# Query and key units ahead of the values, last value tiles between the first scores, and the second head pair's loads after the first pair's arrival

## The edit

In both batches the first three units carry no value tiles between them, units 3 to 7 carry two each, tiles 10 and 11 follow, and tiles 12 to 15 are placed between the score tiles 0, 1 and 2 (they stood before score tile 0 and between 0 and 1). The lists of ScalarE and VectorE follow that order; in the second batch the routing entries move by one unit. SyncE's list issues the four loads of the second head pair only after the four of the first have arrived.

```diff
--- before.py
+++ after.py
@@ -308,7 +308,7 @@
             return V[:, t, half * 512:(half + 1) * 512]
 
 
-        VALUES = ((0,), (1,), (2,), (3,), (4, 5), (6, 7), (8, 9), (10, 11))
+        VALUES = ((), (), (), (0, 1), (2, 3), (4, 5), (6, 7), (8, 9))
 
         def slot_bank(u):
             return 2 * (u % HPB % SLOTS)
@@ -396,6 +396,7 @@
             if b == 0:
                 sp.wait_ge(s_sum[0], 2 * HT)
             load_pair(sp, b * NP)
+            sp.wait_ge(s_pair[0], 16 * PAIR_DMAS * (b * NP // 2 + 1))
             load_pair(sp, b * NP + 1)
             for n in range(b * UPB + 4, (b + 1) * UPB):
                 stage_unit(sp, n)
@@ -678,13 +679,15 @@
                 queries(u)
                 for v in VALUES[u]:
                     values(v)
+            values(10)
+            values(11)
+            pe.wait_ge(s_qklo, UPB)
+            scores(0, [0])
             values(12)
             values(13)
-            pe.wait_ge(s_qklo, UPB)
-            scores(0, [0])
+            scores(0, [1])
             values(14)
             values(15)
-            scores(0, [1])
             pe.wait_ge(s_va, VPB // 2)
             pe.wait_ge(s_vd, VPB // 2)
             scores(0, [2])
@@ -702,19 +705,21 @@
                 queries(UPB + u)
                 for v in VALUES[u]:
                     values(VPB + v)
-                if u == 4:
+                if u == 5:
                     for g in range(2):
                         forward(2, g)
-                if u == 5:
+                if u == 6:
                     logits(2)
+            values(VPB + 10)
+            values(VPB + 11)
+            pe.wait_ge(s_qklo, 2 * UPB)
+            scores(1, [HPB])
             values(VPB + 12)
             values(VPB + 13)
             rank(2)
-            pe.wait_ge(s_qklo, 2 * UPB)
-            scores(1, [HPB])
+            scores(1, [HPB + 1])
             values(VPB + 14)
             values(VPB + 15)
-            scores(1, [HPB + 1])
             pe.wait_ge(s_va, VPB)
             pe.wait_ge(s_vd, VPB)
             pe.wait_ge(r_rk, 3)
@@ -870,16 +875,18 @@
                             values(b * VPB + v)
 
             project(0, range(UPB))
+            values(10)
             values(12)
             values(14)
             loop(0, 0)
 
             for g in range(2):
                 turned(1, g)
-            project(1, range(5))
+            project(1, range(6))
             forward(2, 0)
             forward(2, 1)
-            project(1, range(5, UPB))
+            project(1, range(6, UPB))
+            values(VPB + 10)
             values(VPB + 12)
             values(VPB + 14)
             exps(HPB)
@@ -1200,11 +1207,13 @@
                             values(b * VPB + v)
 
             project(0, range(UPB))
-            values(13)
+            values(11)
             wait_scattered(dve, STAGE)
             maxima(0)
+            values(13)
+            maxima(1)
             values(15)
-            loop(0, 1)
+            loop(0, 2)
 
             for g in range(2):
                 norm_statistics(1, g)
@@ -1215,14 +1224,15 @@
             for g in range(2):
                 residual(2, g)
                 route_statistics(2, g)
-            project(1, range(6))
+            project(1, range(7))
             route_pick(2)
-            project(1, (6, 7))
+            project(1, (7,))
+            values(VPB + 11)
+            maxima(HPB)
             values(VPB + 13)
             rank_copy(2)
-            maxima(HPB)
+            maxima(HPB + 1)
             values(VPB + 15)
-            maxima(HPB + 1)
             maxima(HPB + 2)
             loop(1, 3)
```

## The program it belongs to

```python
def _L0_attn_ref(x, query_proj, key_proj, value_proj, output_proj):
    q = jnp.einsum('bnd,hkd->bnhk', x, query_proj)
    k = jnp.einsum('bnd,hkd->bnhk', x, key_proj)
    v = jnp.einsum('bnd,hvd->bnhv', x, value_proj)
    sim = jnp.einsum('bnkh,bmhk->bnhm', q, k)
    attn = jax.nn.softmax(sim * scale, axis=1)
    o = jnp.einsum('bnhm,bmhv->bnhv', attn, v)
    return jnp.einsum('bnhv,dhv->bnd', o, output_proj)
...
x = x + 0.5 * _L0_ffn_ref(_layernorm(x, axis=-1), ...)
x = x + _L0_attn_ref(_layernorm(x, axis=-1), ...)
x = x + 0.5 * _L0_ffn_ref(_layernorm(x, axis=-1), ...)
```

## Where the time went without the edit

| what | value |
|---|---|
| median of 3 runs | 666.88 us (664.79 to 667.93) |
| profiled execution, its own time | 668.36 us |
| its span | 666.6 us |
| TensorE busy | 616.4 us (92%) |
| VectorE busy | 500.5 us (75%) |
| ScalarE busy | 474.3 us (71%) |
| GpSimd busy | 244.6 us (37%) |
| first score matmul of batch 0, of batch 1 | 155.16 us, 360.94 us |
| first product matmul of batch 0, of batch 1 | 162.87 us, 368.66 us |

### Its profile

One profiled execution on the slowest core, in us unless ns is written; L12 is line 12 of the kernel. 1 busy time (PEld: TensorE's weight loads), 2 busy tenths in 40 slices (PEclk: granted clock), 3 DMA queues, 4 the chain that ended last, 5 costly groups with the idle time before them and its releaser, 6 DMA issues.

```text
span 666.6 us, 12122 instructions
## 1 busy us (share of the span) xinstructions
PE 616.4 (92%) x3697; PEld 372.1 (56%) x3697; DVE 500.5 (75%) x1187; ACT 474.3 (71%) x804; POOL 244.6 (37%) x370
## 2 busy tenths in 40 slices
PE   7559999998999999999998999999999997999990
PEld 6439999984333333333686233333333397999990
DVE  6615557757999999999567899999999723654663
ACT  3307666656899999999334789999999823566651
POOL 4577755620255111111250125521111101477761
PEclk8669999998999999999999799999999997999996
DMA  7835403038961221100037413311210250013423
GB/s 235 333 108 173 125 19 94 26 140 270 196 120 37 63 64 63 64 3 1 1 127 252 158 64 92 92 35 38 64 63 1 73 146 1 30 51 106 129 67 95
DMA packets 53073, 63.68 MB, mean 96 GB/s; under 512 B 6749, under 2 KB 37862, under 8 KB 52756
## 3 DMA queue, kind: packets, MB, share of 16 engines
q1 hardware_dynamic: 48020, 54.47, 27.8%
q0 software_dynamic: 4992, 8.45, 3.9%
HBM read 38.94 MB, written 25.77 MB: 97 GB/s over the span
## 4 chain that ended last, share of the span: by engine, by line
PE 83%; DVE 6%; DMA 4%; issue 3%; POOL 2%; ACT 1%; SPq 0%; DVEq 0%; POOLq 0%; ACTq 0%
PE ps L621 35%; PE ps L609 13%; PE ps L532 12%; PE ps L519 11%; PE ps L640 4%; PE ps L473 2%; DVE ef L1143 1%; PE ps L505 1%; POOL slots L1294 1%; DMA xs<-slots 1%; PE ps L648 1%; PE ps L594 1%; DMA ks<-qk_parts 1%; DMA slots<-xa,spos 1%; PE ps L481 1%
## 5 line engine op out<-in xcount | busy, mean ns | idle before, releaser
L1143 DVE TENSOR_SCALAR_CACHE_REDUCE ef<-ps 128x1024 f32<-128x1024 f32 x256 | 306.9, 1214 | 11.0 <-PE ps L609 5.3
L834 ACT ACTIVATE ef<-ef,nmax 128x1024 f32<-128x1024 f32 x256 | 294.0, 1149 | 14.5 <-DVE ef L1143 8.3
L621 PE MATMUL ps<-ef,vs 128*64 128x512 f32 x1024 | 250.4, 611 | 0.2
L1327 POOL TENSOR_TENSOR vs<-V,rsum 128x128 f32<-128x128 f32 x128 | 50.9, 398 | 274.5 <-DVE rsum L1149 274.5
L621 PEld LDWEIGHTS ps<-ef,vs 128*64 128x64 f32 x1024 | 63.6, 137 | 122.8 <-issue 109.6
L1302 POOL DMA_INDIRECT picked<-ysb,xs x92 | 90.1, 979 | 63.9 <-DVE ysb L1089 49.9
L609 PE MATMUL ps<-qs,ks 64*128 64x512 f32 x512 | 100.3, 451 | 5.9 <-DVE ef L1143 4.5
L1076 DVE TENSOR_TENSOR pre<-ps,bias 128x512 f32<-128x512 f32 x92 | 63.4, 690 | 56.0 <-PE ps L519 50.3
L785 ACT ACTIVATE gel<-pre 128x512 f32<-128x512 f32 x92 | 57.8, 628 | 63.3 <-DVE pre L1076 63.2
L609 PEld LDWEIGHTS ps<-qs,ks 64*128 64x128 f32 x512 | 40.7, 187 | 110.9 <-DVE ef L1143 105.1
L519 PE MATMUL ps<-xT,wt 128*128 128x128 f32 x736 | 98.7, 278 | 1.0 <-ACT wt L777 0.9
(11 more groups left out here) (112 smaller groups left out, 414.4 us busy)
## 6 DMA issues: line engine op xcount, KB each, us to landing
e<-in_w SPq DMA_DIRECT2D x4, 2048.0 KB, 8.7
qs<-qk_parts SPq DMA_DIRECT2D x32, 256.0 KB
ks<-qk_parts SPq DMA_DIRECT2D x32, 256.0 KB
xs<-slots SPq DMA_DIRECT2D x20, 258.0 KB, 4.6
yl<-picked SPq DMA_DIRECT2D x16, 256.0 KB, 3.8
qk_parts<-sthi SPq DMA_DIRECT2D x16, 256.0 KB, 3.9
qk_parts<-stlo SPq DMA_DIRECT2D x16, 256.0 KB, 4.9
slots<-blanks SPq DMA_DIRECT2D x2, 1483.5 KB, 11.1
```

Of the source, the lines that this page charges most:

```text
L621: last = nc.tensor.matmul(bank(6 + half)[x * VD:(x + 1) * VD, :], vs[:, t % VRING, x * VD:(x + 1) * VD], ef[:, (2 * t + x) % ERING, half * ...
L834: nc.scalar.activation(ef[:, c, :], ef[:, c, :], ACT.Exp, scale=-1.0, bias=nmax[:, c:c + 1], accum_out=esum[:, c:c + 1]).then_inc(s_exp, 1)
L1143: nc.vector.tensor_scalar(ef[:, c, :], bank(slot_bank(u), 2), -1.0, None, ALU.mult, ALU.min, accum_out=nmax[:, c:c + 1]).then_inc(s_max, 1)
```

## Timing with the edit

Change in run time: +0.79%.

| what | before | after |
|---|---|---|
| median | 665.88 us (664.79 to 667.93, 6 runs) | 671.75 us (669.14 to 673.12, 6 runs) |
| ratio, 95% interval | | 1.0079 (1.0054 to 1.0103) |
| profiled execution, its span | 668.36 us, 666.6 us | 671.62 us, 669.8 us |
| TensorE busy | 616.4 us | 616.5 us |

The change makes the kernel slower by 0.8%, outside the forecast range. Work is the same on every engine; time was added as waits and as matmuls at half clock. The medians differ by 5.9 us, the ratio makes it 5.3 us (0.0079 of 666 us), and the profiled pair shows 3.2 us: the profiled execution of before (668.36 us) was longer than all six timed ones.

The account below looks back on a forecast made before the run. Each batch's chain from first projection to first products was taken to decide, the rest only shifting. Batch 0's gain of 0.0 to 0.7 us and batch 1's 0.5 us loss nearly cancel: 666.4 us, range 664.0 to 668.4.

Parts of the forecast that it names:

- issuing the units faster: Batch 0, first four units: faster issue shortens little, since the stores already keep the DMA engines full; 0.2 us.
- score tile 0 of batch 0: Start of batch 0's scores: moves from 155.16 to about 153.5 us, a gain of 1.7 us.
- the gain from holding back the second pair's loads: Batch 0, first pair's loads: holding back the second pair takes 1.5 us off their 4.95 us to landing.
- most of the head start was to be handed back: Batch 0: most of the 1.7 us gain at score tile 0 is lost before VectorE's later passes.
- the balance of batch 0: Batch 0, end of the score passes: 161.65 against 161.67 us, the batch gaining 0.0 to 0.7 us.
- the interlock: Batch 0: pass 0, copy 13, pass 1, copy 15 precede score tile 2; copy 15 ends 4.9 us after tile 0 starts.
- The second: batch 1: Batch 1: score tile 0 comes 2.4 us earlier, copy 15 ends about 0.7 us later, some 0.5 us lost.
- the routing: Batch 1, value copies: the route pick behind unit 6 makes TensorE wait for copy 9 as long as before, 1.19 us.
- the clock dip at the loop's start unchanged: Start of the attention loop: the drop in TensorE's clock stays as it was, adding nothing to the sum.
- The lean to a small gain: Whole kernel: within about 0.2 us either way, leaning to gain because early passes let ScalarE's exponentials start early.
- The rival of the prediction: Both batches: early start carries through to the products, 1.7 + 2.4 us, giving 662.8 us; chance 0.17 of over 0.5% faster.

## Review

### Why the prediction was wrong

The main cause of the measured loss is the new placement of the last value tiles between the first score tiles. Alone it made the kernel slower by 0.91% (0.68% to 1.15%), as much as the whole change (0.79%, 0.54% to 1.03%). It delays VectorE's passes over the score tiles (pass n is the one over score tile n), which pace the start of the attention loop, because they now alternate with VectorE's copies of value tiles 13 and 15 and wait for TensorE between them. In the profiles the way from score tile 0 to the first product matmul grew from 7.71 to 9.70 us in batch 0 and from 7.72 to 10.59 us in batch 1, while score tile 0 itself came only 1.06 and 1.65 us sooner. It is not the only cause: with the last value tiles at their old places and the rest of the change kept, the kernel still took 669.43 us (ratio 1.0043).

- Right: the stores of the first four units are bound by the DMA engines, so issuing the units faster gives next to nothing. They moved at 387 GB/s with a share of 1.00, and the last arrived 9.19 us after the projections began, as before (9.17 us). The Trainium skill ("DMA: Bandwidth & Descriptors", Specifications) puts a core's share of HBM at about 358 GB/s and the fabric's ceiling at 435; the trace's 383 to 387 GB/s lies above the first and below the second, and the measured rate decides.
- Right by luck: score tile 0 of batch 0 was forecast for about 153.5 us and began at 153.65. The projections had begun 0.45 us sooner in that execution; measured from their start the gain was 1.06 us, not 1.7. The term that was too large is the gain from holding back the second pair's loads, 1.5 us: the first pair's last transfer took 3.87 us instead of 4.95, and 3.83 us in one execution without any held-back load.
- Right: most of the head start was to be handed back because VectorE must do pass 0, copy 13, pass 1, copy 15 before score tile 2 may be written. The trace has that order, and 0.88 us between copy 15 and pass 2 (forecast 0.9).
- The step that failed first: the balance of batch 0, the head start against the interlock (copies 13 and 15 between VectorE's passes, and score tile 2 behind copy 15). The prediction summed to a gain of 0.0 to 0.7 us; its own times, 161.65 against 161.67 us, give only the 0.0. Measured from the projections' start, the head start was 0.64 us smaller, and copy 15 ended 5.24 us after score tile 0 began, not 4.9. Pass 3 began at 160.92 us, 0.5 us later than before, though the stage had begun 0.45 us sooner. The first product was 0.93 us late relative to the projections.
- The second: batch 1. Forecast were score tile 0 2.4 us sooner and 0.5 us lost; measured 1.65 us sooner and 1.22 us lost. Copy 15 ended 1.5 us later, measured from the projections' start, not 0.7. The term that the sum left at nothing is the routing: its logits matmuls stand one unit later in TensorE's list and started 11.94 us after the projections' start instead of 10.87. VectorE's route pick and the value copies behind it moved by the same 1.07 us. With nothing changed but the units packed ahead of the values, the logits matmuls started 0.92 us later, the first product came 0.92 us later, and the kernel took 668.34 us against 666.51 us (ratio 1.0028). One more unit ahead of the logits is 0.68 us; ScalarE's waits for the stores before it may refill a staging buffer (1.83 us at their longest) were followed by only one wait of TensorE for a copy of ScalarE's in that stretch, 0.27 us. No run moved the routing alone. With the last value tiles alone moved, the first product of batch 1 came only 0.16 us later.
- The third: "the clock dip at the loop's start unchanged". Before, half clock lasted 3.4 us in batch 0; after, 6.8 us, and that loop took 1.35 us more. TensorE was busy for 0.94 us before and 0.77 us after in the stretch of 2 us in which it fell. The Trainium skill ("TensorE: Matmul & The Clock Gate", What's actually happening) says that the clock has only two levels and follows how busy the engine has been, and that the same kernel varies from run to run in it. The rows here agree: granted clock 1.00 and 0.50, a value between them only in a stretch with a switch, and half clock for 6.8 us or for 17.1 us per batch in profiles of closely related kernels. By idle matmuls in the waits the changed kernel fell from 671.75 to 669.41 us and the kernel before from 666.27 to 664.31 us, so this is a cost that both have. The distance between the two shrank by about a quarter, with half clock still there for 10.2 us in batch 1 of the filled changed kernel. By the mean granted clock of all recorded executions, an estimate, some 1.6 of 5.2 us go with the clock.
- Not seen: holding back the second pair's loads also holds back what stands behind them in SyncE's list, two 1.48 MB fills and then the third pair's loads. With the loads held back alone TensorE waited 2.7 us for the third pair in the loop and the kernel took 667.68 us (ratio 1.0022, not distinguishable from 1). With held-back loads and early units, and the last value tiles at their old places, the wait was 5.1 us and the ratio 1.0043. In the change as made there is no such wait: its first product of batch 0 comes 24.87 us after the projections' start, against 22.43 us with the loads held back alone. Without the held-back loads its ratio stayed at 1.0077. The Trainium skill ("DMA: Bandwidth & Descriptors", Queues, rings and completion order) says that each DMA engine takes the descriptors of one issuing engine's queue in the order of the ring. The trace agrees as far as it goes: the third pair's last load took 9.99 and 11.36 us to arrive behind the fills, 3.87 us in batch 0's first pair.
- The lean to a small gain, 666.4 us where the prediction's own terms added up to slightly more than before, had no term behind it: that the early passes let the exponentials start early did not bring the first product forward in either batch.
- The rival of the prediction, that the early score tiles carry through to the products (662.8 us), is refuted: with the last value tiles alone moved, score tile 0 of batch 1 came 2.7 us sooner and the first product 0.16 us later.

What stays open: the parts do not add up. Alone they cost 0.91%, 0.28% and 0.22%, together 0.79%. That the late third pair disappears behind the later loop start is seen in the traces and would act in that direction; its size is not shown. Also, with the last value tiles moved in batch 0 only the loss was 0.35%, so by subtraction batch 1 holds the larger part of 0.91%; the one profile with both batches moved shows it in batch 0 (3.27 us) and not in batch 1 (0.16 us). That profile had half clock ahead of batch 0's score tile 1; a single execution does not tell where the median loses. So it is shown that the placement costs the time, and not how its cost divides between waits at full clock and longer half clock. Freeing score tile 2 from copy 15 took 1.0 and 1.3 us out of the way from tile 0 to the first product, but its ratio (1.0054, 1.0024 to 1.0084) does not separate from the change's.

### What to carry to other kernels

Starting a chain's first link earlier is worth nothing if the work displaced is put between its next links: find the engine that paces the stretch (here VectorE, 1.15 us a pass) and keep other work, and dependences on it, out of its sequence. Here the place ahead of score tile 0, where that engine waits for the transfer of the first pair anyway, was the cheaper one for the last value tiles. When entries are moved, follow also the other chain that passes through the same lists: here a unit ahead of the routing moved the whole routing with it. A wait put into an in-order issuing queue delays everything behind it, so follow the list to the next deadline, two stages on, before calling it harmless.

### What the runs showed of the hardware

TensorE's clock fell to half during stretches of many short waits, and what that costs depends on where it falls. With the last value tiles between the score tiles, the way from score tile 0 to the first product took 9.2 and 9.3 us in batch 0 of two executions at full clock (one of them with the waits filled), 9.7 us with half clock in its last 2 us, 11.0 us with 3.4 us of half clock near its start, and 13.7 to 14.5 us in the executions where half clock covered most of it. With the tiles at their old places it took 7.2 to 7.8 us; no execution of those had half clock over that whole way, so it is not shown that the new order is the more exposed of the two. The length of half clock in one batch was 3.4, 6.8, 10.2 or 17.1 us in these profiles, and some had none. The times spread with it: the kernel before took 662.93 to 669.45 us, at mean granted clocks of 0.966 and 0.949, and the one with the change but for its last value tiles 665.93 to 675.27 us.
